# Weight turns of a later stage, split around the last routing step of the first attention

## The diff under test

TensorE turns weight sets 0 to 5 ahead of the last iteration and sets 6 to 13 inside it, between the last tile's router matmul and its rank matmul. ScalarE evicts sets 6 to 13 between the routing's tanh and the copy of the kept rows. The bias matmuls run after the last iteration. Skipped TensorE steps no longer wait for a slot of the ring of three PSUM banks, and the wait for ScalarE's `y` step ahead of the weights is gone.

```diff
+WEIGHTS_AHEAD = 6
...
-    def on_scalar(self, act, it, part):
+    def on_scalar(self, act, it, part, ahead_of_kept=None):
...
         act.activation(self.th[:, :], self.bank[:, P:P + E0], ACT.Tanh, scale=0.5).then_inc(self.SC.sem, 1)
+        if ahead_of_kept is not None:
+            ahead_of_kept()
         if not (isinstance(it, int) and it == 0):
             act.wait_ge(self.scattered, 16 * TOP0 * it)
         act.activation(self.kept[:, :], self.xf[:, :], ACT.Copy).then_inc(self.SC.sem, 1)
...
                         if n in ("v2", "y", "pt0") and routes(it - 2):
                             route.on_tensor(pe, it - 2, ("v2", "y", "pt0").index(n))
+                            if n == "y" and isinstance(it, int) and it == TILES + 1:
+                                finish.on_tensor(pe, WEIGHTS_AHEAD, len(finish.sets))
+                        if not runs(n, it):
+                            PE.skip(pe, n, it)
+                            continue
                         if n in RING:
                             i = RING.index(n) - RSLOTS
                             pe.wait_ge(SC.sem, SC.at(RING[i], it if i >= 0 else it - 1))
-                        if not runs(n, it):
-                            PE.skip(pe, n, it)
-                            continue
...
                 def weights_ahead():
                     pe.wait_ge(VE.sem, VE.at("sub3", TILES - 1))
-                    pe.wait_ge(SC.sem, SC.at("y", TILES))
-                    finish.on_tensor(pe)
+                    finish.on_tensor(pe, 0, WEIGHTS_AHEAD)
                 over_tiles(nc.tensor, body, ahead_of_last=weights_ahead)
+                finish.bias_on_tensor(pe)
                 plan.on_tensor(pe)
...
+                def rest_of_weights():
+                    finish.on_scalar(act, WEIGHTS_AHEAD, len(finish.sets))
...
-                            route.on_scalar(act, it - 2, ("v2", "k0").index(n))
+                            last_one = isinstance(it, int) and it == TILES + 1
+                            route.on_scalar(act, it - 2, ("v2", "k0").index(n), rest_of_weights if last_one else None)
...
-                over_tiles(nc.scalar, body, ahead_of_last=lambda: finish.on_scalar(act))
+                over_tiles(nc.scalar, body, ahead_of_last=lambda: finish.on_scalar(act, 0, WEIGHTS_AHEAD))
```

More of the change, by code:

```diff
@@ L893, in __init__, with on_tensor @@
         self.sets = [range(k, min(k + 4, BLOCKS)) for k in range(0, BLOCKS, 4)]
-    def on_tensor(self, pe):
+    def on_tensor(self, pe, first, end):
         g = self.g
-        pe.wait_ge(g["raw_in"], g["n_raw"])
-        for n, blocks in enumerate(self.sets):
+        if first == 0:
+            pe.wait_ge(g["raw_in"], g["n_raw"])
+        for n, blocks in list(enumerate(self.sets))[first:end]:
             if n >= 4:
@@ L904, in on_tensor, with bias_on_tensor @@
             last.then_inc(self.turned, 1)
+    def bias_on_tensor(self, pe):
+        g = self.g
         pe.wait_ge(g["weights1_in"], g["n_late"])
@@ L910, in on_tensor, with on_scalar @@
         last.then_inc(self.biased, 1)
-    def on_scalar(self, act):
+    def on_scalar(self, act, first, end):
         g = self.g
-        for n, blocks in enumerate(self.sets):
+        for n, blocks in list(enumerate(self.sets))[first:end]:
             act.wait_ge(self.turned, n + 1)
```

## What the kernel has to compute

```python
x = x + tanh(g_xattn[0]) * L0_xattn(ctx_1024, layernorm(x), mask)    # latents attend to ctx and to themselves, 16 heads
x = x + tanh(g_ffn[0]) * L0_ffn(layernorm(x))                        # 64 experts of 128x128x128, top 4
x = x + tanh(g_xattn[1]) * L1_xattn(layernorm(x), ctx_1024, ctx_1024, mask)
x = x + tanh(g_ffn[1]) * L1_ffn(layernorm(x))                        # 32 experts, top 8, and a shared one

def L0_ffn(x):                       # x: 4096 x 128
    sel = sigmoid(x @ expert_sel.T)
    sel_val, sel_idx = top_k(sel, 4)
    gates = zeros.at[arange(N)[:, None], sel_idx].set(sel_val)
    h = einsum('nd,kde->nke', x, keys)
    return einsum('nke,kev->nv', relu(h) * gates[:, :, None], values)
```

## Baseline

| what | value |
|---|---|
| median of 3 runs | 1657.81 us (1657.17 to 1659.47) |
| profiled execution: its own time | 1659.6 us |
| profiled execution: span | 1658.0 us |
| PE (TensorE) busy | 1524.7 us (92%) |
| DVE (VectorE) busy | 1236.3 us (75%) |
| ACT (ScalarE) busy | 891.0 us (54%) |
| POOL (GpSimd) busy | 730.6 us (44%) |
| mean granted TensorE clock | 0.969 |

### One profiled run, no edit

One profiled execution on the slowest core, in us unless ns is written; L12 is line 12 of the kernel. 1 busy time (PEld: TensorE's weight loads), 2 busy tenths in 40 slices (PEclk: granted clock), 3 DMA queues, 4 the chain that ended last, 5 costly groups with the idle time before them and its releaser, 6 DMA issues. The chain is left out here.

```text
span 1658.0 us, 52370 instructions
## 1 busy us (share of the span) xinstructions
PE 1524.7 (92%) x16560; PEld 1196.4 (72%) x16561; DVE 1236.3 (75%) x3345; ACT 891.0 (54%) x2023; POOL 730.6 (44%) x1000
## 2 busy tenths in 40 slices
PE   2999999999999973899489999999979999999999
PEld 2788788788788762899367887787756666666666
DVE  5788888888888863673168888887757777777776
ACT  1676766766776641455255666665523333333333
POOL 4134434434434434122477777777223333333333
PEclk9999999999999986899799999999979999999999
DMA  8600000000000043566200000000000000000000
GB/s 213 181 14 13 19 13 13 17 14 13 17 15 13 16 118 117 163 191 187 78 23 25 25 21 24 25 24 21 9 2 5 5 5 5 5 5 5 5 5 7
DMA packets 83903, 69.29 MB, mean 42 GB/s; under 512 B 17506, under 2 KB 73170, under 8 KB 83730
## 3 DMA queue, kind: packets, MB, share of 16 engines
q1 hardware_dynamic: 66178, 36.54, 8.0%
q0 software_dynamic: 12416, 30.17, 5.9%
q10 hardware_dynamic: 5264, 2.01, 0.4%
HBM read 41.41 MB, written 27.26 MB: 41 GB/s over the span
## 5 line engine op out<-in xcount | busy, mean ns | idle before, releaser
L1618 ACT ACTIVATE d_th<-d_g_bank 128x512 f32<-128x512 f32 (+1 forms) x160 | 85.6, 535 | 242.8 <-PE d_u_bank L1557 121.1
L1767 POOL TENSOR_TENSOR d_h<-d_a,d_wts 128x512 f32<-128x512 f32 x128 | 134.5, 1050 | 98.5 <-DVE d_a L1659 64.9
L1427 POOL DMA_INDIRECT c_fetched<-expert_outputs,c_out_rows x128 | 138.3, 1081 | 41.7 <-issue 40.7
L456 POOL DMA_INDIRECT expert_tokens<-r_kept,r_rows x128 | 130.8, 1022 | 54.2 <-issue 45.5
L1585 PE MATMUL d_y_bank<-wT,d_hT 128*128 128x128 f32 x1088 | 148.4, 278 | 0.0
L1585 PEld LDWEIGHTS d_y_bank<-wT,d_hT 128*128 128x128 f32 x1088 | 134.0, 192 | 12.6 <-issue 8.9
L1649 DVE SCALAR_TENSOR_TENSOR d_a<-d_th,d_g_bank 128x512 f32<-128x512 f32 (+1 forms) x160 | 96.9, 606 | 56.0 <-ACT d_th_l L1630 28.0
L1554 PE MATMUL d_g_bank<-wT,d_xfT 128*128 128x512 f32 x256 | 133.1, 602 | 2.3 <-DVEq L68 1.2
L1557 PE MATMUL d_u_bank<-wT,d_xfT 128*128 128x512 f32 x256 | 131.6, 596 | 0.0
L670 PE MATMUL a_ring<-b_values,a_kvT 128*128 128x512 f32 x256 | 127.4, 607 | 0.8 <-PEq L68 0.6
L850 POOL TENSOR_TENSOR a_tmp<-a_mv,eps 128x1 f32<-128x1 f32 x32 | 14.5, 454 | 250.0 <-DVE a_mv L827 244.0
(11 more groups left out here) (237 smaller groups left out, 3967.1 us busy)
## 6 DMA issues: line engine op xcount, KB each, us to landing
b_rows<-expert_tokens SPq DMA_DIRECT2D x192, 64.0 KB, 1.9
expert_outputs<-b_y POOLq DMA_DIRECT2D x48, 256.0 KB, 2.9
b_values<-in_L_ffn_values_dram SPq DMA_DIRECT2D x8, 512.0 KB, 5.9
ctx_sb<-in_ctx_dram SPq DMA_DIRECT2D x4, 512.0 KB, 7.7
x_sb<-in_x_dram SPq DMA_DIRECT2D x4, 512.0 KB, 7.6
expert_tokens<-r_kept,r_rows POOLq DMA_INDIRECT x128
c_fetched<-expert_outputs,c_out_rows POOLq DMA_INDIRECT x128, 2.6
out_dram<-x_sb SPq DMA_DIRECT2D x32, 64.0 KB, 1.5
```

What stands on the lines that cost most here:

```text
L456: pool.indirect_dma_start(g["xs"], bass.IndirectOffsetOnAxis(self.rows[:, j:j + 1], 0), self.kept[:, :], None, bounds_check=E0 * REGION - ...
L1427: pool.indirect_dma_start(fetched[:, j, :], None, g["ys"], bass.IndirectOffsetOnAxis(rows_u[:, j:j + 1], 0), bounds_check=SLOTS0 * P - 1). ...
L1618: ins = act.activation(th[:, q % 2, 0:WIDTH[q]], g_bank[:, q % 2, 0:WIDTH[q]], ACT.Tanh, scale=0.5)
L1767: pool.tensor_tensor(h[:, q % 2, :].rearrange("p (e i) -> p e i", e=8), a[:, q % 2, :].rearrange("p (e i) -> p e i", e=8), wts[:, 8 * q:8 ...
```

## On the chip

New time over old: 0.997, so close to no change.

| | before | after |
|---|---|---|
| median of 10 runs each | 1658.39 us (1656.31 to 1662.12) | 1653.74 us (1651.81 to 1655.87) |
| profiled execution: its own time, span | 1659.6 us, 1658.0 us | 1654.0 us, 1652.4 us |
| mean granted TensorE clock | 0.969 | 0.975 |

The ratio of after to before is 0.997, with a 95% interval from 0.996 to 0.998: 4.65 us faster by the medians.

The account below looks back on a forecast made before the run. The prediction took the last tile's serial routing in the first attention's drain to bound the kernel. The rank matmul's likeliest gain, kept through the zero stores, gave 1657.8 - 3.7 = 1654.1 us, range 1652.2 to 1656.8.

Parts of the forecast that it names:

- The routing chain of the last tile bounds the drain: End of the first attention: the serial chain from routing transpose through rank matmul to zero stores and next block sets the time.
- The rank matmul gains 2.5 to 4.5 us, likeliest 3.7: Last tile: the rank matmul moves from 638.54 to between 634.0 and 636.0, likeliest 634.8.
- Six sets ahead take until about 628.0: Ahead of the last routing transpose: about 0.85 us a set, TensorE free at about 628.0, logits ending at about 630.0.
- The eight sets behind the logits: Before the last rank matmul: about 4 us at the fast pace (ScalarE evictions some 0.6 us apart), about 6 at the slow.
- The waits for a slot of the ring at skipped steps: On the last tile's routing path: ring waits at skipped steps cost nothing.
- The bias sums fall under VectorE's planning: Behind the last rank matmul: the 2 us of bias sums fit where TensorE waited 6.2 us for VectorE's planning.
- The zero stores keep their length: Between expert counts and the next block: the stores still take about 18.4 us, so the gain stays.
- The strongest way to the other side: Next stage and loops behind: another phase gives back 4 us, ending at about 1658.1, not faster; no separate chance given.

## Afterwards

### Why the prediction was right

The measured outcome, 4.65 us faster at a ratio of 0.997 (0.996 to 0.998), comes from the serial routing of the last tile. Its rank matmul comes 4.20 us sooner behind the one of the tile before (11.86 against 16.06 us), and the experts' counts, the 18.4 to 18.8 us of zero stores and the next block follow it. About 1 us of these 4.20 is the clock of the one profile before, as told below.

The largest part is the bias sums, which stood ahead of the last rank matmul. Four kernels without the waits at skipped steps, whose profiles all have a short slow stretch of the clock and not the long one of the profile before, give their worth and that of the split of the weight sets:

| rank matmul of tile 30 to that of tile 31, us | bias sums ahead of the rank matmul | bias sums behind it |
|---|---|---|
| all 14 sets ahead of the last iteration | 15.02 | 12.89 |
| six ahead, eight inside | 14.36 | 11.86 |

The bias sums are worth 2.13 to 2.50 us, the split 0.66 to 1.03 us, both together 3.16 us. The times go the same way: with the bias sums alone moved the ratio was 0.9985, and with them alone put back ahead of the rank matmul it was 0.999.

Point by point:

- *The routing chain of the last tile bounds the drain, the end of the first attention, and the next block moves with it.* Right: the rank matmul came 4.20 us sooner and, with 1.04 us from ahead of the drain, the next block 4.91 us sooner.
- *The rank matmul gains 2.5 to 4.5 us, likeliest 3.7.* Right by the distance from tile 30 to 31: 4.20 us in the two profiles. In the span it came 5.24 us earlier, since 1.04 us were gained ahead of that. That the size fits is in part luck: 3.7 was read off a profile with a long slow stretch of the clock, and with the clock alike the rank matmul gained 3.16 us.
- *Six sets ahead take until about 628.0, 0.85 us each, and hold TensorE up to the normed rows.* This step missed. They took 2.81 us at a granted clock of 1.00, not 5.1, and TensorE then idled 2.36 us for the normed rows. ScalarE was free sooner too, so the rows set the start and the logits ended 7.02 us behind the rank matmul of tile 30, where the sum had 7.5 (622.5 to 630.0). That half a microsecond is what separates the 4.20 us from the 3.7.
- *The eight sets behind the logits take 4 us at the fast pace and 6 at the slow one.* Right in size: 4.59 us, of which the first part ran at a clock of 0.50; the skipped steps behind them, 0.46 us that the sum had left out, came on top. The stated spacing does not give these times: eight times 0.6 and 0.85 us are 4.8 and 6.8 us, and the row of seven evictions in 3.75 us gives 0.53 us at the fast pace ((3.75 - 0.60) / 6), not 0.6. That the clock falls in other places was not foreseen: it was at 1.00 until 627 us, and fell about when TensorE resumed behind 2.36 us of idleness. Before, it fell at about 622, towards the end of 2.81 us of idleness; the same 2.81 us left it at 1.00 in the profile after.
- *The waits for a slot of the ring at skipped steps cost nothing on this path.* Right for the order of before: with all sets ahead the distance was 12.88 us with them and 12.89 without. Wrong for the order of after: with them put back, the rank matmul came 0.34 us later, since a skipped step then waits for ScalarE's step behind the rest of the evictions. They also cost something two iterations further up, ahead of the path that the step spoke of, where ScalarE's copy waits over 5 us for a scatter: TensorE resumed 0.75 us behind the start of that copy with the waits and 0.33 without. These 0.42 us are a part of the 1.04 us from ahead of the drain; they had no term in the sum.
- *The bias sums fall under VectorE's planning.* Right: TensorE still waited 3.75 us for the planning behind them. That they were the largest term was not said: the sum went from one arrangement to the other and never priced its parts.
- *The zero stores keep their length.* Nearly: ScalarE's queue issued them in 18.79 us instead of 18.44, and 0.33 us was given back between the rank matmul and the next block. In all eight profiles the two go together: five issue them in 18.74 to 18.80 us and take 22.01 to 22.13 us to the next block, three in 18.44 to 18.48 us and 21.72 to 21.82 us. The three are those in which the stores began latest (639.05 us and later). What sets it was not tried.
- *The strongest way to the other side: the stages behind fall into another phase and give back 4 us.* It did not happen in the profile after: from the next block to the end it took 997.1 us, against 997.7 before. But such a loss exists: in the profile of the kernel with all 14 sets ahead and the bias sums moved, the same stages took 1000.4 us.

The profile that the prediction was read from was itself a slow draw. Its 55 transposes took 8.90 us, and three other kernels with all sets ahead of the last iteration took 7.69 to 7.77 us: in it the clock stayed at 0.50 until about 628.7, in those three it was at 1.00 by 626. Against such a draw the rank distance of before would be 15.0 us (it was 15.02 with the ring waits alone removed) and the gain in it 3.2 us. With the 0.42 us from the waits further up, this makes about 3.6 us of structure. How often the kernel before draws the long slow stretch was not measured, so the split of the 4.65 us between structure and clock stays open within about 1 us; the interval of the ratio is 3.3 to 6.6 us and holds both 3.6 and 4.65.

The Trainium skill, "TensorE: Matmul & The Clock Gate", section "What's actually happening", says that a gate sets TensorE's clock by how busy the engine has been of late. The traces agree as far as they go: both falls, to a granted 0.50, came at or after a stretch of idleness (2.81 and 2.36 us), though the kernel after kept 1.00 behind a first stretch of 2.81 us.

### What to carry to other kernels

At the end of a pipeline, look for work of a later stage that lies in an engine's queue ahead of the last serial chain, and move it behind the last instruction that the chain needs; filler that must stay goes into the chain's own gaps, and no more than the gap holds. Six sets ahead need not be the best split: in the kernel after TensorE idled 2.36 us ahead of the routing transpose, and the rank matmul came 1.71 us behind VectorE's sums, so a few more sets ahead are the next thing to try; no split between six and 14 was run. Price each moved part by itself: here the eight bias sums and their wait for another engine were worth 2.13 to 2.50 us, the split of the 55 transposes 0.66 to 1.03 us. A wait kept at a skipped step ties two engines together for nothing: here it cost 0.42 us where the other engine was held up by a scatter, 0.34 us where it was behind its evictions, and nothing that shows with all sets ahead. Compare such small parts only between profiles whose clock ran alike: a slow stretch of another length moved the same 55 transposes by 1.2 us.

### What the runs showed of the hardware

- The granted TensorE clock fell to 0.50 around idle gaps of 2.36 us (kernel after) and 2.81 us (kernel before), but stayed at 1.00 behind another gap of 2.81 us (kernel after, 24 transposes from 621.85 on), and the same 24 transposes took 2.81 us at 1.00, where six evictions 0.85 us apart at 0.50 show about 5.1 us. Where the slow stretch lies changed with the order of the work by a few us, and its length from one profile to the next by some 3 us.
- Six ScalarE evictions of 128x512, 0.60 us each on their own, took 3.04 us in a row, some 0.49 us apart ((3.04 - 0.60) / 5): they overlap. Whether TensorE's sets, 0.47 us each in that stretch (2.81 / 6), or ScalarE set this pace was not tried.
- Steps that ScalarE skips cost almost nothing under a running eviction: with the bias sums alone moved, the next activation started 0.16 us behind the end of the last eviction, with ten skipped steps between them.
- Steps that TensorE skips showed their length where nothing covered them: with all 14 sets ahead and the bias sums moved, its routing transpose came 1.02 us behind the last set, with nine skipped steps between them and its rows long ready. Behind the sets in the kernel after, seven took 0.46 us.
